# Cross attention in steps of two pairs: queries and output in three fp32r passes of 256 columns, exponentials and sums on ScalarE

## The chip, the cores and the metric

One core of a Trainium2 chip runs the whole program in one launch. The metric is the device time of that core in microseconds (us); the time before is the median of three runs, and a profiled execution of its own comes with it. Engines are called PE (TensorE, with its weight loads PEld), ACT (ScalarE), DVE (VectorE), POOL (GpSimd) and SP (which issues DMAs).

## The reference

64 batches of 64 tokens with 128 features. The layer-normed tokens are the queries ("latents") of a cross attention with 16 heads of 64 over 128 keys: the 64 tokens of a second input `ctx` and the 64 latents themselves. Its output is gated by a tanh and added to x. Then two layers follow, each of them a local attention and a gated MLP.

```
xn, ln = layer_norm(ctx), layer_norm(layer_norm(x))
q  = (ln @ Wq) * 64**-0.5                       # 16 heads of 64
k, v = split(concat([xn, ln], axis=1) @ Wkv)    # 128 keys
sim = where(mask, -max, q @ k.T)                # per head 64 x 128
x1 = x + tanh(g_xattn) * (softmax(sim) @ v @ Wout + bout)
y  = layer_norm(x1)
for l in range(2):  y = local_attention_and_mlp(y, l)
out = x1 + tanh(g_ffn) * y
```

Everything is float32. The weights are folded per head before the loop: A = Wq Wk^T and B = Wv Wout (128x128 each), so that scores are (ln A) k^T and the output is the sum over heads of (P k) B.

## The kernel before, in words

There are 32 pairs of batches. A **unit** is one batch and eight heads, so a pair has four units and the cross attention 128; `uu` numbers the units of a pair, and n = 4t + uu all of them. The five engines run programs of their own, written out by hand, and wait for each other by semaphores alone; each engine takes its instructions in the order written. The loop bodies below (`body`) are that order: in every unit each engine does one piece of work for the current unit and pieces of older units behind it.

In a unit PE makes the scores of unit n (`scores`, 4 fp32 matmuls of 128 columns and one bf16 matmul of the mask row), a quarter of the output of the pair two back (`cross_out`, 4 fp32 matmuls), transposes probabilities (`probs_transposed`, 4), makes a quarter of the next pair's queries (`queries`, 4 fp32 matmuls of 128 columns: two batches), and mixes keys with probabilities (`mixed`, 3 fp32r passes of 512 columns). The trace records an fp32 matmul as two instructions and an fp32r pass as one. The three passes are a split of fp32 numbers into a high and a low part: high x high, high x low, low x high.

DVE takes the maxima of the scores in PSUM (L930), subtracts them (L933), sums the exponentials (L938) and takes the reciprocal (L940); ACT takes the exponential in one instruction of 512 columns (L746); POOL multiplies by the reciprocal (L1267). The transposed probabilities leave PSUM in two parts, the high one by ACT (`probsT_out`, PTh, L737) and the low one by DVE (`probsT_split`, PTl, L969). ACT also takes the queries (L732) and the mixed keys (L753) out of PSUM. Once a pair, rows are normalised and keys transposed and copied (`row_stats`, `normalise`, `keys_transposed`, `keysT_out`, `keys_high`), and the output of a pair is added to x and normalised (`add_cross`, `x1_stats`, `x1_normalise`). PSUM has 8 banks: two for scores, two for queries, and one each for transposed probabilities, mixed keys, output and transposed keys.

The rest of the program (two times local attention and MLP) begins when the output of the last pair has been added (semaphore `mlp_phase_done`).

Of the kernel before, what the change touches and what calls it, by code (L numbers as in the profile page):

```python
# [108 lines left out]
def build(nc, x, ctx_t, mask, g_x, g_f, wq, wkv, wout, bout, g_media, b_media, g_latent, b_latent,  # L109
# [4 lines left out]
    with stack:  # L114
# [5 lines left out]
        def sem(name):  # L120
# [43 lines left out]
        QP = sb("QP", [P, 2, 2, XH, SEQ])
        YT = sb("YT", [P, 2, XH, 2, SEQ])
# [17 lines left out]
        Wh = sb("Wh", [P, 3 * INNER], fp32r)  # L183
        Wl = sb("Wl", [P, 3 * INNER], fp32r)
# [44 lines left out]
        nTh = sb("nTh", [P, 512], fp32r)  # L229
        nTl = sb("nTl", [P, 512], fp32r)  # L230
# [3 lines left out]
        u = sb("u", [P, 2, 3, 512])  # L234
# [143 lines left out]
        s_S, s_max, s_sub, s_exp = sem("scores"), sem("maxima"), sem("shifted"), sem("exps")  # L378
        s_sum, s_rec, s_pn = sem("sums"), sem("reciprocals"), sem("probs_normalised")
        s_PT, s_PTe = sem("probs_transposed"), sem("probsT_in_sbuf")  # L380
        s_Y, s_Ye = sem("mixed_keys"), sem("mixed_keys_in_sbuf")
# [8 lines left out]
        s_OUT, s_xa, s_x1 = sem("cross_out"), sem("cross_out_added"), sem("x1_ready")  # L390
        S_BANK, Q_BANK, PT_BANK, Y_BANK, OUT_BANK, KT_BANK = (0, 1), (2, 3), 4, 5, 6, 7
        STEPS = 4 * pairs
# [10 lines left out]
        def _(pe):  # L403
# [32 lines left out]
            def keys_transposed(t, par):  # L436
                pe.wait_ge(s_KN, t + 1)
                wait(pe, s_KTe, t)
                for b in range(2):
                    last = nc.tensor.transpose(bank[KT_BANK][:, b * KEYS:(b + 1) * KEYS],  # L440
                                               KN[:, par, b, :], ident[:, :])
                last.then_inc(s_KT, 1)

            def queries(t, par, c):
                pe.wait_ge(s_KTe, t + 1)
                wait(pe, s_Qe, 4 * t + c - 1)
                for i in range(4):
# [4 lines left out]
            def probs_transposed(n, uu):  # L452
                pe.wait_ge(s_pn, n + 1)
                wait(pe, s_PTl, n)
                for i in range(4):
                    last = nc.tensor.transpose(bank[PT_BANK][:, i * P:(i + 1) * P], Pr[:, uu, i, :], ident[:, :])  # L456
                last.then_inc(s_PT, 1)

            def scores(t, par, uu):
                n, b, half = 4 * t + uu, uu // 2, uu % 2  # L460
                pe.wait_ge(s_Qe, 4 * t + 2 * half + 2)
                pe.wait_ge(s_KTe, t + 1)
                wait(pe, s_sub, n - 1)
                for i in range(4):
                    h = 8 * half + 2 * i
                    nc.tensor.matmul(bank[S_BANK[uu % 2]][:, i * P:(i + 1) * P], QP[:, par, b, h:h + 2, :],  # L466
                                     KT[:, par, b, :], start=(i == 0), stop=False, skip_group_check=True)

                m = mask_row[:, bass.ds(2 * t + b, 1), :].to_broadcast([P, 4, SEQ])
                sv = bank[S_BANK[uu % 2]][:, :].rearrange("p (a k) -> p a k", a=4)[:, :, 0:SEQ]  # L470
# [3 lines left out]
            def mixed(t, par, uu):  # L474
                n, b = 4 * t + uu, uu // 2
                pe.wait_ge(s_PTl, n + 1)
                pe.wait_ge(s_KX, t + 1)
                wait(pe, s_Ye, n)


                for k, (l, r) in enumerate(((KXh, PTh), (KXh, PTl), (KXl, PTh))):
                    last = nc.tensor.matmul(bank[Y_BANK][:, :], l[:, par, b, :], r[:, uu % 2, :],  # L482
# [3 lines left out]
            def cross_out(t, par, quarter):  # L486
                if quarter == 0:
                    pe.wait_ge(s_Ye, 4 * t + 4)
                    wait(pe, s_xa, t)
                for h in range(4 * quarter, 4 * quarter + 4):  # L490
                    last = nc.tensor.matmul(bank[OUT_BANK][:, 0:DIM], YT[:, par, h, :, :], Bm[:, h, :],  # L491
                                            start=(h == 0), stop=(h == XH - 1))
                if quarter == 3:
                    last.then_inc(s_OUT, 1)

            pe.wait_ge(s_aa, 2)
            pe.wait_ge(s_av, 2)
            pe.wait_ge(s_ba, 2)
            pe.wait_ge(s_bv, 2)
            keys_transposed(0, 0)  # L500
            for c in range(4):
                queries(0, 0, c)
            keys_transposed(1, 1)
# [3 lines left out]
            def body(t0):  # L507
                for dt in range(2):
                    t = t0 + dt
                    par = dt  # L510
                    for uu in range(4):


                        tl, ul = (t, 0) if uu == 3 else (t - 1, uu + 1)
                        if valid(t, pairs):
                            scores(t, par, uu)
                        if valid(t - 2, pairs):
                            cross_out(t - 2, par, uu)
                        if valid(tl, pairs):
                            probs_transposed(4 * tl + ul, ul)  # L520
                        if uu == 3 and valid(t + 2, pairs):
                            keys_transposed(t + 2, par)
                        if valid(t + 1, pairs):
                            queries(t + 1, 1 - par, uu)
                        if valid(t - 1, pairs):
                            mixed(t - 1, 1 - par, uu)

            body(0)
            with pe.Fori(1, pairs // 2 - 2) as k:
                body(k * 2)  # L530
            body(pairs - 4)
            body(pairs - 2)
            body(pairs)
# [155 lines left out]
        def _(act):  # L689
# [20 lines left out]
            for g in (0, 2):  # L710
                act.wait_ge(s_pa, g + 1)
                act.activation(Am[:, g // 2:8:2, :], bank[g][:, :], ACT.Copy).then_inc(s_aa, 1)
            for g in (0, 2):
                act.wait_ge(s_pb, g + 1)
                act.activation(Bm[:, g // 2:8:2, :], bank[4 + g][:, :], ACT.Copy).then_inc(s_ba, 1)
# [5 lines left out]
            def keysT_out(t, par):  # L721
                act.wait_ge(s_KT, t + 1)
                wait(act, s_S, 4 * (t - 1))
                wait(act, s_Q, 4 * (t - 1))
# [680 lines left out]
```

## Time and profile before

| | |
|---|---|
| median of three runs | 1218.87 us (1216.74 to 1224.81) |
| profiled execution | 1211.18 us, span 1209.4 us |
| mean granted PE clock | 0.984 of full speed |
| PE, DVE, ACT, POOL busy | 93%, 84%, 56%, 60% |
| scores of the first unit begin | 32.50 us |
| scores of the last unit begin | 539.46 us |
| first matmul of the first layer's attention | 559.05 us |

How to read the profile: the page gives busy shares and the chain of work that ended last; a view by windows gives busy time in a stretch; the timeline lists instructions by start time, in microseconds from the start of the span, and merges equal neighbours (x8). The start of one instruction to the start of the next on its engine, called its **step** here, is what it costs in a row of work; its duration is longer, since the end of one overlaps the begin of the next.

### The profile page before, as it was taken

What the parts mean: (1) busy time and instruction counts of PE and PEld (TensorE: products, weight loads), DVE (VectorE), ACT (ScalarE), POOL (GpSimd) and SP (SyncE); (2) the same over time, 40 slices, a digit from 0 to 9 for tenths busy, and PEclk for the clock granted to TensorE, in tenths of its full rate; (3) what the DMA queues carried; (4) which work ended last, traced back from release to release, by engine and by line L of the source; (5) the groups of instructions that cost most, each with busy time, mean ns of one, the idle gap of its engine ahead of it and who ended that gap; (6) DMA issues with size and microseconds to landing.
All of it is one profiled execution on the core that took longest, in us unless ns stands there. A gap on an engine that the chain in (4) does not pass through costs nothing.

```text
span 1209.4 us, 32596 instructions
## 1 busy us (share of the span) xinstructions
PE 1124.5 (93%) x11224; PEld 984.4 (81%) x11224; DVE 1018.3 (84%) x2256; ACT 672.0 (56%) x1315; POOL 730.1 (60%) x920
## 2 busy tenths in 40 slices
PE   6899999999999999997899999979959999999797
PEld 5799999999999999995787777757747777777586
DVE  3899999999999999985888888848758888888596
ACT  2555555555555655553666666733336666666432
POOL 4455445555545555545888888831248888888234
PEclk8999999999999999998999999989989999999999
DMA  9300000000001000001111111100011111111001
GB/s 214 81 2 0 0 0 0 0 0 0 0 0 41 0 0 0 2 1 30 30 28 29 28 27 27 23 24 28 1 37 29 30 26 30 27 27 22 6 18 53
DMA packets 75045, 27.88 MB, mean 23 GB/s; under 512 B 56883, under 2 KB 72925, under 8 KB 74846
## 3 DMA queue, kind: packets, MB, share of 16 engines
q1 hardware_dynamic: 73244, 26.53, 9.7%
q8 instruction: 41, 0.67, 0.2%
q10 hardware_dynamic: 1730, 0.43, 0.2%
q14 instruction: 30, 0.25, 0.1%
HBM read 12.30 MB, written 2.10 MB: 12 GB/s over the span
## 4 chain that ended last, share of the span: by engine, by line
PE 70%; DVE 17%; issue 7%; ACT 2%; POOL 1%; DMA 1%; DVEq 1%; ACTq 0%; SPq 0%; POOLq 0%
PE bank L562 9%; PE bank L491 7%; PE bank L448 6%; PE bank L609 5%; PE bank L466 5%; PE bank L645 5%; PE bank L569 5%; PE bank L592 4%; PE bank L482 4%; PE bank L577 3%; PE bank L585 3%; PE bank L456 3%; PE bank L551 3%; DVE Pr L933 3%; DVE mx L930 2%
## 5 line engine op out<-in xcount | busy, mean ns | idle before, releaser
L1267 POOL TENSOR_TENSOR Pr<-Pr,rc 128x512 f32<-128x512 f32 x128 | 133.1, 1040 | 219.1 <-DVE rc L940 219.1
L737 ACT ACTIVATE PTh<-bank 128x512 fp32r<-128x512 f32 x128 | 76.4, 597 | 171.8 <-PE bank L456 171.8
L491 PE MATMUL bank<-Bm,YT 128*128 128x128 f32 x1024 | 137.5, 278 | 5.8 <-ACT YT L753 4.6
L466 PEld LDWEIGHTS bank<-KT,QP 128*128 128x128 f32 x1024 | 133.6, 191 | 10.8
L448 PE MATMUL bank<-KT,Am 128*128 128x128 f32 x1024 | 136.7, 278 | 0.5 <-ACT KT L726 0.5
L491 PEld LDWEIGHTS bank<-Bm,YT 128*128 128x128 f32 x1024 | 124.3, 192 | 13.9 <-ACT YT L753 12.5
L466 PE MATMUL bank<-KT,QP 128*128 128x128 f32 x1024 | 134.9, 275 | 0.0
L448 PEld LDWEIGHTS bank<-KT,Am 128*128 128x128 f32 x1024 | 126.0, 194 | 0.9 <-ACT KT L726 0.9
L746 ACT ACTIVATE Pr<-Pr 128x512 f32<-128x512 f32 x128 | 80.6, 629 | 47.8 <-DVE Pr L933 45.5
L795 ACT ACTIVATE Pf<-Pf 128x512 f32<-128x512 f32 x64 | 40.4, 631 | 116.1 <-DVE Pf L1054 116.1
L930 DVE TENSOR_REDUCE mx<-bank 128x4 f32<-128x512 f32 x128 | 87.8, 686 | 18.0 <-PE bank L471 13.6
L1290 POOL TENSOR_TENSOR XC<-XC 128x512 f32<-128x512 f32 x64 | 80.9, 1278 | 30.3 <-DVE XC L1042 29.5
L933 DVE TENSOR_TENSOR Pr<-bank,mx 128x512 f32<-128x512 f32 x128 | 88.5, 691 | 10.8
L969 DVE TENSOR_TENSOR PTl<-bank,PTh 128x512 fp32r<-128x512 f32 x128 | 87.1, 680 | 4.4 <-ACT PTh L737 4.0
L938 DVE TENSOR_REDUCE sm<-Pr 128x4 f32<-128x512 f32 x128 | 86.4, 675 | 0.0
L1042 DVE TENSOR_TENSOR QP<-bank,RT 128x1024 f32<-128x1024 f32 x64 | 77.7, 1220 | 9.5 <-PE bank L562 6.9
L1290 POOL TENSOR_TENSOR qr<-QP 128x512 f32<-128x512 f32 x64 | 81.0, 1280 | 3.8 <-DVE QP L1042 3.3
L1042 DVE TENSOR_TENSOR XC<-bank,RT 128x1024 f32<-128x1024 f32 x64 | 77.7, 1219 | 6.4 <-PE bank L562 4.1
L456 PE MATMUL bank<-ident,Pr 128*128 128x128 f32 x512 | 77.3, 273 | 2.5 <-DVE PTl L969 1.7
L1071 DVE TENSOR_REDUCE ssc<-XC 128x16 f32<-128x1024 f32 x64 | 77.3, 1208 | 0.0
L732 ACT ACTIVATE QP<-bank 128x512 f32<-128x512 f32 x128 | 74.7, 584 | 4.0 <-PE bank L448 4.0
L753 ACT ACTIVATE YT<-bank 128x512 f32<-128x512 f32 x128 | 75.9, 593 | 1.6 <-PE bank L482 1.1
(174 smaller groups left out, 3150.1 us busy)
## 6 DMA issues: line engine op xcount, KB each, us to landing
VX<-V SPq DMA_DIRECT2D x128, 64.0 KB, 2.2
yc<-XC SPq DMA_DIRECT2D x64, 32.0 KB
yc<-XC SPq DMA_DIRECT2D x128, 15.8 KB
XC<-in_ctx SPq DMA_DIRECT2D x1, 1664.0 KB, 20.9
XC<-in_x SPq DMA_DIRECT2D x1, 1664.0 KB, 24.1
out<-XC SPq DMA_DIRECT2D x3, 512.0 KB, 3.2
QP<-in_L_xattn_Wkv SPq DMA_DIRECT2D x1, 1024.0 KB, 7.8
XC<-in_L_ffn_wqkv SPq DMA_DIRECT2D x2, 512.0 KB, 3.8
```

What stands on the lines that cost most here:

```text
L448: last = nc.tensor.matmul(bank[Q_BANK[c % 2]][:, i * P:(i + 1) * P], Am[:, 4 * c + i, :], KT[:, par, :, SEQ:KEYS], start=True, stop=True)
L456: last = nc.tensor.transpose(bank[PT_BANK][:, i * P:(i + 1) * P], Pr[:, uu, i, :], ident[:, :])
L466: nc.tensor.matmul(bank[S_BANK[uu % 2]][:, i * P:(i + 1) * P], QP[:, par, b, h:h + 2, :], KT[:, par, b, :], start=(i == 0), stop=False, sk ...
L491: last = nc.tensor.matmul(bank[OUT_BANK][:, 0:DIM], YT[:, par, h, :, :], Bm[:, h, :], start=(h == 0), stop=(h == XH - 1))
L562: last = nc.tensor.matmul(bank[w][:, :], l[:, p, :], r[:, w * 512:(w + 1) * 512], start=(k == 0), stop=(k == 2))
L930: dve.tensor_reduce(mx[:, uu, :], sv, AX.X, ALU.max).then_inc(s_max, 1)
L933: dve.tensor_tensor(Pr[:, uu, :, :], sv, mx[:, uu, :, None].to_broadcast([P, 4, KEYS]), ALU.subtract).then_inc(s_sub, 1)
L938: dve.tensor_reduce(sm[:, uu, :], Pr[:, uu, :, :], AX.X, ALU.add).then_inc(s_sum, 1)
L969: dve.tensor_tensor(PTl[:, uu % 2, :], bank[PT_BANK][:, :], PTh[:, uu % 2, :].bitcast(fp32), ALU.subtract).then_inc(s_PTl, 1)
L1042: return dve.tensor_tensor(rab[p][:, w, :, :, :], src[:, None, :, :].to_broadcast([P, 2, FH, DH]), RT[:, w, :, None, :].to_broadcast([P, 2 ...
L1267: pool.tensor_tensor(Pr[:, uu, :, :], Pr[:, uu, :, :], rc[:, uu, :, None].to_broadcast([P, 4, KEYS]), ALU.mult).then_inc(s_pn, 1)
L1290: last = pool.tensor_tensor(qr[p][:, w, :, :].rearrange("p h (s d) -> p h s d", s=2), cos, sin, ALU.add)
```

## The change

Work goes in steps of two pairs, eight units. Of the first four units all are of heads 0 to 7 (four batches), of the last four of heads 8 to 15. Queries are made for four batches together: a unit makes two heads in three fp32r passes of 256 columns each (L458). The output is made by features, not by tokens: weights B, moving columns 4 batches x 64 latents, two heads a unit in three fp32r passes of 256 columns (L503); after two pairs a DVE copy (L969) and two transposes on PE (L512) turn it back. A and B, the latents (KLh, KLl) and the mixed keys (Yh, Yl) are therefore held in a high and a low part: ACT writes the high, DVE subtracts for the low (`latents_low`, `mixed_low`). The softmax scale goes into A.

DVE's subtraction and sum are gone: the maxima come out negated (L960), and ACT takes, from PSUM, one exponential for each 128 columns with the maximum as a bias column and the sum as an accumulator output (L772, four in a unit). The queries' bank is now one, the mixed keys have two. ACT takes the queries out first in a unit, then the exponentials, then PTh (L760) and the mixed keys (L780).

```
-                last = nc.tensor.matmul(bank[Q_BANK[c % 2]][:, i * P:(i + 1) * P], Am[:, 4 * c + i, :],
-                                        KT[:, par, :, SEQ:KEYS], start=True, stop=True)
+            for i in range(2):
+                for k, (l, r) in enumerate(((Ah, KLh), (Ah, KLl), (Al, KLh))):
+                    last = nc.tensor.matmul(bank[bk][:, i * 256:(i + 1) * 256],
+                                            l[:, 8 * hh + 2 * c + i, :], r[:, sp2, :, :], ...)
...
-                last = nc.tensor.matmul(bank[OUT_BANK][:, 0:DIM], YT[:, par, h, :, :], Bm[:, h, :], ...)
+            for h in (2 * c, 2 * c + 1):
+                for k, (l, r) in enumerate(((Bh, Yh), (Bh, Yl), (Bl, Yh))):
+                    last = nc.tensor.matmul(bank[OUT_BANK][:, 0:256], l[:, 8 * hh + h, :], r[:, hh, h, :], ...)
...
+        def out_transposed(s):                                   # PE, once in two pairs
+            for i in range(2):
+                last = nc.tensor.transpose(bank[KT_BANK][:, 256 + i * P:256 + (i + 1) * P],
+                                           outT[:, i * P:(i + 1) * P], ident[:, :])
...
         def exps(n, u4):                                         # ACT
-            act.wait_ge(s_sub, n + 1)
-            act.activation(Pr[:, uu, :, :], Pr[:, uu, :, :], ACT.Exp, scale=X_SCALE).then_inc(s_exp, 1)
+            act.wait_ge(s_max, n + 1)
+            wait(act, s_PT, n - 3)
+            for i in range(4):
+                last = act.activation(Pr[:, u4, i, :], sv[:, i, :], ACT.Exp, bias=mx[:, u4, i:i + 1],
+                                      accum_out=sm[:, u4, i:i + 1])
+            last.then_inc(s_exp, 1)
...
         def softmax_first(n, uu):                                # DVE
-            dve.tensor_reduce(mx[:, uu, :], sv, AX.X, ALU.max).then_inc(s_max, 1)
-            dve.tensor_tensor(Pr[:, uu, :, :], sv, mx[...].to_broadcast([P, 4, KEYS]), ALU.subtract)
+            dve.tensor_reduce(mx[:, uu, :], sv, AX.X, ALU.max, negate=True).then_inc(s_max, 1)
         def softmax_second(n, uu):
             dve.wait_ge(s_exp, n + 1)
-            dve.tensor_reduce(sm[:, uu, :], Pr[:, uu, :, :], AX.X, ALU.add).then_inc(s_sum, 1)
             dve.reciprocal(rc[:, uu, :], sm[:, uu, :]).then_inc(s_rec, 1)
...
+        def body(s, sp2):                                        # ACT's order in a unit
+            for u in range(8):
+                queries_out(n + 4, ...); exps(n, b4); probsT_out(n - 3, ...); mixed_out(n - 4, ...)
+                if b4 == 2: keysT_out(t + 3, ...)
+                if b4 == 1: keys_high(t + 2, ...)
...
+        def body(s, sp2):                                        # DVE's order in a unit
+            for u in range(8):
+                probsT_split(n - 4, ...)
+                if u == 0: cross_outT(s - 2)
+                if b4 == 3: latents_low(t + 3, ...)
+                softmax_first(n, b4)
+                mixed_low(n - 5, ...)
+                ...                                              # adding, statistics, normalising
+                softmax_second(n, b4)
```

(The bodies are shortened to the calls and their order; PE's order in a unit is scores, queries, probabilities transposed, mixed keys, output.)

How the order moves, at the three engines that wait for each other. ACT before, one unit, the last of a pair (Pr are the probabilities, QP the queries, YT the mixed keys):

```order
L737 ACTIVATE PTh<-bank 128x512
L746 ACTIVATE Pr<-Pr 128x512
L726 ACTIVATE KT<-bank 128x256
L732 ACTIVATE QP<-bank 128x2x256
L753 ACTIVATE YT<-bank 128x8x64
```

and now, the copies of keys at the end of one unit and the next unit:

```order
L746 ACTIVATE KT<-bank 128x256
L749 ACTIVATE KLh<-bank 128x128
L755 ACTIVATE QP<-bank 128x4x128
L772 ACTIVATE Pr,sm<-bank,mx 128x128 x4
L760 ACTIVATE PTh<-bank 128x512
L780 ACTIVATE Yh<-bank 128x8x64
```

PTh stood ahead of the exponential and now stands behind the four of them; the copies of keys (KT) got a second instruction (KLh).

DVE before, one unit:

```order
L930 TENSOR_REDUCE mx<-bank 128x4
L933 TENSOR_TENSOR Pr<-bank,mx 128x512
L938 TENSOR_REDUCE sm<-Pr 128x4
L940 RECIPROCAL rc<-sm 128x4
L969 TENSOR_TENSOR PTl<-bank,PTh 128x512
```

and now, one unit, the last of a half:

```order
L1012 TENSOR_TENSOR PTl<-bank,PTh 128x512
L982 TENSOR_TENSOR KLl<-bank,KLh 128x128
L960 TENSOR_REDUCE mx<-bank 128x4
L989 TENSOR_TENSOR Yl<-bank,Yh 128x8x64
L937 TENSOR_TENSOR V<-R 128x2
L939 TENSOR_TENSOR V<-V,MX 128x2
L941 TENSOR_SCALAR V<-V 128x2
L964 RECIPROCAL rc<-sm 128x4
```

The split PTl, which needs ACT's PTh, now stands ahead of the maxima (mx) that ACT's next exponentials need, and so does KLl in every fourth unit.

PE before, one unit ahead of the first output (KN are the keys, of which two transposes come once in a pair):

```order
L466 MATMUL bank<-KT,QP 128x128 x4
L471 MATMUL bank<-mask_row,ones 128x4x64
L456 MATMUL bank<-ident,Pr 128x128 x4
L448 MATMUL bank<-KT,Am 128x128 x4
L482 MATMUL bank<-PTh,KXh 128x512
L482 MATMUL bank<-PTl,KXh 128x512
L482 MATMUL bank<-PTh,KXl 128x512
```

and now, the queries and the output of one unit:

```order
L458 MATMUL bank<-KLh,Ah 128x256
L458 MATMUL bank<-KLl,Ah 128x256
L458 MATMUL bank<-KLh,Whl 128x256
L467 MATMUL bank<-ident,Pr 128x128 x4
L492 MATMUL bank<-PTh,KXh 128x512
L492 MATMUL bank<-PTl,KXh 128x512
L492 MATMUL bank<-PTh,KXl 128x512
L503 MATMUL bank<-Yh,Bh 128x256
L503 MATMUL bank<-Yl,Bh 128x256
L503 MATMUL bank<-Yh,Bl 128x256
```

Four fp32 matmuls of 128 columns became six passes of 256 columns, for the queries (L458, of which three of a unit's six stand here) and for the output (L503, likewise). Whl is the space in which Al, the low part of A, lies.

## Rows read from the trace of the kernel before

**Rows 1.** Page: share of the span by engine; chain that ended last.
```profile
PE 1124.5 (93%) x11224; PEld 984.4 (81%) x11224; DVE 1018.3 (84%) x2256; ACT 672.0 (56%) x1315; POOL 730.1 (60%) x920
...
PE 70%; DVE 17%; issue 7%; ACT 2%; POOL 1%; DMA 1%; DVEq 1%; ACTq 0%; SPq 0%; POOLq 0%
```
**Rows 2.** Windows: stretch, its length, busy us of PE, PEld, DVE, ACT, POOL; clock.
```profile
200.00:300.00 100.00, 99.14 (x796) 93.84 (x796) 93.39 (x239) 57.75 (x111) 53.42 (x69) 1.00 0.00 0
```
**Rows 3.** Timeline, PE, one unit: start, us, engine, line, out<-in, shapes, count.
```profile
213.15 1.05 PE L466 MATMUL bank<-KT,QP 128*128 128x128 f32 x8
214.04 0.27 PE L471 MATMUL bank<-mask_row,ones 128*128 x1
214.15 1.06 PE L491 MATMUL bank<-Bm,YT 128*128 128x128 f32 x8
215.04 0.60 PE L456 MATMUL bank<-ident,Pr 128*128 128x128 f32 x4
215.48 1.06 PE L448 MATMUL bank<-KT,Am 128*128 128x128 f32 x8
216.29 0.48 PE L482 MATMUL bank<-PTh,KXh 128*128 128x512 f32 x1
216.60 0.39 PE L482 MATMUL bank<-PTl,KXh 128*128 128x512 f32 x1
216.83 0.40 PE L482 MATMUL bank<-PTh,KXl 128*128 128x512 f32 x1
217.07 0.28 PE L466 MATMUL bank<-KT,QP 128*128 128x128 f32 x1
```
**Rows 4.** Timeline: first queries, first and last scores, last addition, first matmul behind it.
```profile
26.76 5.69 PE L448 MATMUL bank<-KT,Am 128*128 128x128 f32 x32 [0.47 <-ACT KT L726]
...
32.50 1.06 PE L466 MATMUL bank<-KT,QP 128*128 128x128 f32 x8
...
539.46 1.05 PE L466 MATMUL bank<-KT,QP 128*128 128x128 f32 x8
...
556.68 0.35 DVE L946 SCALAR_TENSOR_TENSOR X<-bank,tg,X 128x128 f32<-128x128 f32 x1 [3.14 <-PE bank L491]
...
559.05 0.50 PE L562 MATMUL bank<-Wh,hTh 128*128 128x512 f32 x1 [1.41 <-DVE hTl L1083]
```
**Rows 5.** Timeline, ACT: instructions that follow one another with no wait.
```profile
213.56 0.58 ACT L732 ACTIVATE QP<-bank 128x512 f32<-128x512 f32 x1
214.04 0.59 ACT L753 ACTIVATE YT<-bank 128x512 f32<-128x512 f32 x1
...
600.88 0.28 ACT L828 ACTIVATE hTh<-bank 128x128 fp32r<-128x128 f32 x1
601.06 0.59 ACT L833 ACTIVATE YT<-bank 128x512 f32<-128x512 f32 x1
```
**Rows 6.** Groups by form, ACT: shapes, count | busy us, mean ns | idle before.
```profile
L737 ACT ACTIVATE PTh<-bank 128x512 fp32r<-128x512 f32 x128 | 76.4, 597 | 171.8 <-PE bank L456 171.8
...
L854 ACT ACTIVATE QP<-bank,b1g 128x512 f32<-128x512 f32 x32 | 22.0, 689 | 68.6 <-PE bank L645 68.6
L828 ACT ACTIVATE hTh<-bank 128x128 fp32r<-128x128 f32 x64 | 17.7, 277 | 19.3 <-PE bank L616 15.0
...
L821 ACT ACTIVATE rl<-ss 128x16 f32<-128x16 f32 x64 | 13.3, 208 | 5.2 <-DVE ss L1073 5.2
```
**Rows 7.** Timeline, DVE: maxima, split and what follows the split.
```profile
214.92 0.68 DVE L930 TENSOR_REDUCE mx<-bank 128x4 f32<-128x512 f32 x1
...
217.22 0.69 DVE L969 TENSOR_TENSOR PTl<-bank,PTh 128x512 fp32r<-128x512 f32 x1
217.82 0.53 DVE L907 TENSOR_TENSOR V<-R 128x2 f32<-128x2 f32 x1
```
**Rows 8.** Groups, DVE: the subtraction and the sum that go.
```profile
L933 DVE TENSOR_TENSOR Pr<-bank,mx 128x512 f32<-128x512 f32 x128 | 88.5, 691 | 10.8
...
L938 DVE TENSOR_REDUCE sm<-Pr 128x4 f32<-128x512 f32 x128 | 86.4, 675 | 0.0
```

More of the change, by code:

```diff
@@ L496, in _, with cross_out @@
[L496 to L500, printed above, removed]
+            def cross_out(m, s, hh, c):
+                if c == 0:
+                    pe.wait_ge(s_Yl, m + 4)
+                    if hh == 0:
+                        wait(pe, s_oT, s)
+                for h in (2 * c, 2 * c + 1):
+                    for k, (l, r) in enumerate(((Bh, Yh), (Bh, Yl), (Bl, Yh))):
+                        last = nc.tensor.matmul(bank[OUT_BANK][:, 0:256], l[:, 8 * hh + h, :], r[:, hh, h, :],
+                                                start=(hh == 0 and h == 0 and k == 0),
+                                                stop=(hh == 1 and h == HPB - 1 and k == 2))
+                last.then_inc(s_OUT, 1)
@@ L501, in _ @@
+            keys_transposed(1, 1, 1, 0, 0)
             for c in range(4):
-                queries(0, 0, c)
-            keys_transposed(1, 1)
+                queries(c, c, 0, 0, 2, (Q_BANK, Y_BANK[0])[c % 2], c - 1)
+            pe.wait_ge(s_bv, 4)
+            keys_transposed(2, 0, KT_BANK, 0, 0)
             pe.wait_ge(s_mr, 2)
             pe.wait_ge(s_cb, 2)
[L507 to L533, printed above, removed]
+            def body(s, sp2):
+                for u in range(8):
+                    n, hh, b4, t = 8 * s + u, u // 4, u % 4, 2 * s + u // 4
+                    if valid(n, UNITS):
+                        scores(s, sp2, u)
+                    if valid(n + 4, UNITS):
+                        queries(n + 4, b4, 1 - hh, 1 - sp2 if hh else sp2, 2 * s + (4 if hh else 2),
+                                Q_BANK, n + 4)
+                    if valid(n - 3, UNITS):
+                        probs_transposed(n - 3, (u - 3) % 4)
+                    if b4 == 2 and valid(t + 3, pairs):
+                        keys_transposed(t + 3, 1 - hh, KT_BANK, t + 3, 2 * s - 2 if hh else 0)
+                    if u == 4 and valid(s - 2, SUPER):
+                        out_transposed(s - 2)
+                    if valid(n - 4, UNITS):
+                        mixed(n - 4, 2 * s - 2 + 2 * hh + b4 // 2, 2 * (sp2 if hh else 1 - sp2) + b4 // 2, b4 % 2, u % 2)
+                    if valid(n - 8, UNITS):
+                        cross_out(n - 8, s - 1, hh, b4)
@@ L536, in att_tile @@
+            body(0, 0)
+            body(1, 1)
+            with pe.Fori(1, SUPER // 2 - 1) as k:
+                body(k * 2, 0)
+                body(k * 2 + 1, 1)
+            for s in range(SUPER - 2, SUPER + 2):
+                body(s, s % 2)
             def att_tile(need, t, s4):
@@ L1029, in _ @@
             dve.wait_ge(s_xp, 16)
-            body(2)
-            with dve.Fori(2, pairs // 2 - 2) as k:
-                body(k * 2)
-            body(pairs - 4)
-            body(pairs - 2)
-            body(pairs)
-            body(pairs + 2)
+            body(2, 0)
+            body(3, 1)
+            with dve.Fori(2, SUPER // 2 - 1) as k:
+                body(k * 2, 0)
+                body(k * 2 + 1, 1)
+            for s in range(SUPER - 2, SUPER + 2):
+                body(s, s % 2)
```

426 lines of the change are left out of this document (236 added, 190 removed).

## The prediction

> **What bounds the kernel now.** I read the page first. PE is busy 93% and holds 70% of the chain that ended last, DVE 17% [rows 1]. The change touches only the cross attention, so I went to that stage by windows: in 100 us of it PE is busy 99.14, DVE 93.39, ACT 57.75 and POOL 53.42, at a clock of 1.00 (2.4 GHz) [rows 2]. PE bounds it, DVE is close behind, ACT has 42 us in 100 free. The timeline of PE then gives the parts of a unit as steps [rows 3]: scores 0.89, mask 0.11, output 0.89, transposes 0.44, queries and mixed keys together 1.59 (eight records at 0.11 are 0.89, three 512-column passes at 0.23 are 0.70). That is 3.92 from 213.15 to 217.07. Two key transposes a pair, at 0.11 like the others, add 0.055 to a unit: 3.98. The first scores begin at 32.50 and the last, 127 units on, at 539.46 [rows 4]: 3.99 a unit. So a unit costs what PE's work costs, and nothing else.
>
> **PE's part.** Removed: output and queries in fp32, 1.78 a unit. Added: twelve fp32r passes of 256 columns. No row has such a pass. Nearest are the fp32r pass of 512 columns at 0.23 and the mask, one bf16 pass of 256 columns, at 0.11 [rows 3]. Half of 0.23 is 0.115, and I take that; the ends are 0.111 (the mask, or one record of an fp32 matmul) and 0.125 (a 512-column pass has some 0.02 above 512 columns at 2.4 GHz; if that is a fixed part it stays whole). Twelve make 1.38. Added too are two transposes in eight units (0.03). Sum: 3.98 - 1.78 + 1.38 + 0.03 = **3.61** (3.56 to 3.73). Were PE still the bound, 127 x 0.38 = 48 us would go.
>
> **DVE's load falls.** The subtraction and the sum go (691 and 675 ns [rows 8], steps of about 0.60). The low part of the mixed keys comes in (like the split, step 0.60 [rows 7]), and per pair the latents' low part and half a copy, about 0.5. Per unit that is 0.6 - 0.1 = 0.5 less than 0.934 x 3.99 = 3.73, so about 3.2. DVE's load is no bound at 3.6. POOL's work is the same. SP's queue and its transfers are untouched.
>
> **ACT's load grows, by a price that no row has.** One exponential of 512 columns goes (step about 0.5); four of 128 columns with a bias column and an accumulator output come. Call the step of one of these s. From below: a copy of 128 columns from PSUM (L828) is followed 0.18 later [rows 5]; a bias column makes an instruction of 512 columns 689 ns where one without takes 597, so +0.09 [rows 6]. s is at least 0.27, with the sum for nothing. From above: the same with no overlap, 0.277 + 0.092 = 0.37, and behind it the sum as an instruction of its own with the 208 ns of the smallest one (L821) [rows 6]: 0.58. In between, a small instruction that overlaps as its neighbours do: the overlap is 0.597 - 0.48 or 0.277 - 0.18, about 0.10 [rows 5], so L821 would step 0.11. The read-out of one column is nearest to that row, and I take **s = 0.38**. ACT's unit is then queries 0.48, PTh 0.49, mixed keys 0.49, keys and latents about 0.2, and 4s = 1.52: 3.2. That fits under 3.6, but the order of the work makes it dearer.
>
> **The new ring.** ACT takes PTh of unit n-3 only behind the four exponentials of unit n. DVE's next unit begins with the split of that PTh, and only then come the maxima of unit n+1, for which ACT's next exponentials wait. One turn of this ring is one unit: 4s, PTh 0.60 [rows 6], split 0.60 (217.22 to 217.82), maxima 0.68 [rows 7], and three hand-overs of some 0.04: 4s + 2.0. In every fourth unit the split is followed by the latents' low part, for which ACT must first take the mixed keys, the keys and the latents (0.49 + 0.27 + 0.28, less the split's time): some 0.55 more, 0.14 on average. The output's copy in every eighth adds 0.05. So the ring takes 4s + 2.2, at s = 0.38 **3.72**. That is above PE's 3.61. PE waits little, because its scores and queries lie inside the ring's slack, but where units alternate between the two limits I allow 0.03 more: **3.75 a unit**.
>
> **The ends.** ACT and DVE each write four parts of A and four of B where each had two. DVE's eight at about 0.6 replace four, and the latents' low parts come before the first queries: these, at 26.76 now [rows 4], start about 2 us later. They have 24 passes of one record where there were 32 records in 5.7 us, so they take about 1.5 us less. At the end the output of two pairs needs a copy (0.4), two transposes and their hand-over (0.5), and two additions, statistics and normalisings where one stood between 556.68 and 559.05 [rows 4] (+1.5); the last 32 fp32 records of output become 24 passes (-0.8). Together +0.5 and +1.6; I take +3 for both with what I may have missed, bounds 0 and 6.
>
> **Sum.** 127 x (3.99 - 3.75) = 30.5 off, 3 on: 27.5 us less. The profiled execution took 1211.18 us (1209.4 of it span), so 1183.7. The median of the runs shown lies 7.7 above that execution. Expected median: **1191 us**. A measurement of this kernel tells about 1% (12 us) from no change, the runs of before lying 0.7% apart.
>
> **Rivals.**
> - *PE stays the bound* (s up to 0.34: ring 3.56 or less). For it: an accumulator needs no pass over data. Against it: no row shows an output that is free. 3.64 a unit, -44.5 + 3: 1177. The Trainium skill, "ScalarE: Activation LUTs", What ACT_TABLE_LOAD costs, gives an ACTIVATE with a pointer bias 280 ns + 0.833 ns a column, of which about 93 ns overlap with the next, and no price for the accumulator. By that s would be 0.294, the ring 3.38 and the time this rival's; the trace agrees on the bias (597 to 689).
> - *Even.* s between 0.42 and 0.465 puts the ring at 3.88 to 4.06, where it was: 1207 to 1231. What goes on PE turns into a wait for PTl.
> - *Slower: the ring becomes the bound above 3.99*, which is s over 0.45. It happens if the sum is an instruction of its own that waits for the exponential to drain, so that nothing overlaps: 0.37 + 0.11 = 0.48, ring 4.12, +16.5 + 3: 1238; at the upper bound 0.58, ring 4.52, +67 + 3: 1289. For it: each exponential's sum must be complete before it can be read. Against: ACT's neighbours overlap in every row of the trace. The Trainium skill, "VectorE: DVE Perf Modes", Two Vector instructions with no wait between them, says that an operation which also writes out its accumulator is two instructions, the main one and an accumulator read. If ScalarE does likewise, a unit has eight instructions of ACT in the place of one; no run here shows it yet, and the bounds above hold either way.
> - *The passes don't run as one.* If 256 columns of fp32r went like fp32 (four records' time, 0.445 a pass), a unit would be 2.2 + 5.3 = 7.6 and the time near 1670. Against it: at 512 columns a pass is one record at 0.23.
>
> **Chances.** Forecast (3.65 to 3.87 a unit, 1181 to 1207) 0.36; PE stays the bound 0.27; even 0.17; slower 0.17; passes slow 0.03. Faster by over 1%: 0.63; within 1%: 0.17; slower: 0.20. Range: down to PE's best, 3.56 a unit (-54.6 + 1: 1165), rounded up to 1168 since both ends must be best; up to s = 0.485, 1240. Outside lie about 0.03 below and 0.16 above.
>
> **What would show it.** The step from one exponential (L772) to the next is s; at 0.38 with a ring of 3.7 PE shows idle time ahead of the probabilities' transposes (L467), ended by DVE's PTl (L1012), and DVE idle ahead of L1012, ended by ACT's PTh. If s is under 0.34, PE is still busy 99% of that stage. L458 and L503 should step 0.11 to 0.125. First scores to last: 127 x 3.75 = 476 us where it was 507. The layers behind it should take what they took, 650 us from 559.05 to the end. The prediction is wrong at its root if s is over 0.45, or if PE waits for something other than PTl: the single bank of the queries, or the low part of the mixed keys (L989) ahead of the output.

## The result and the profile after

The changed kernel takes **1175.23 us** (median; 1174.04 to 1175.70), the kernel before 1221.59 (1216.74 to 1224.81, with a fourth run beside the three known ahead): ratio 0.966, 95% interval 0.961 to 0.971. The forecast was 1191. The result lies inside the stated range (1168 to 1240) but under the band of the forecast (1181 to 1207). The time that came is that of the rival *PE stays the bound* (1177), in part by luck, as shown below.

The page of the changed kernel, the busy shares by engine and the chain that ended last, against [rows 1]:

```profile
PE 1087.3 (93%) x10744; PEld 944.4 (80%) x10744; DVE 917.6 (78%) x2180; ACT 783.4 (67%) x2247; POOL 729.8 (62%) x920
...
PE 74%; ACT 9%; DVE 9%; issue 5%; POOL 1%; ACTq 1%; DVEq 0%; POOLq 0%
```

And 100 us of the cross attention (stretch, length, busy us of PE, PEld, DVE, ACT, POOL, granted clock), against [rows 2]:

```profile
200.00:300.00 100.00, 99.33 (x773) 93.58 (x772) 79.39 (x251) 85.69 (x318) 56.86 (x74) 1.00 0.00 0
```

PE is as busy as it was, though it has less to do: the stage got shorter and PE still fills it. DVE fell from 93.39 to 79.39, ACT rose from 57.75 to 85.69. DVE's 17% of the chain became 9% each for DVE and ACT.

The ends, on the timeline of PE (start, us, engine, line, out<-in, shapes, count), against [rows 4]: first scores, the start of the last scores, first matmul of the layers.

```profile
35.81 1.01 PE L476 MATMUL bank<-KT,QP 128*128 128x128 f32 x7
...
503.04 0.50 PE L476 MATMUL bank<-KT,QP 128*128 128x128 f32 x3
...
524.23 1.22 PE L580 MATMUL bank<-Whl,hTh 128*128 128x512 f32 x2 [2.04 <-DVE hTl L1149]
```

With the spans, 1209.4 and 1173.3, these divide the difference of the two profiled executions:

| stage | before | after | difference | forecast |
|---|---|---|---|---|
| to the first scores | 32.50 | 35.81 | +3.3 | +0.5 |
| first to last scores, 127 units | 506.96 | 467.23 | -39.7 | -30.5 |
| last scores to the layers | 19.59 | 21.19 | +1.6 | +1.6 |
| the layers | 650.4 | 649.1 | -1.3 | 0 |
| span | 1209.4 | 1173.3 | -36.1 | -27.5 |

The forecast's parts for the two ends are +0.5 and +1.6; its sum took +3 for both, which makes -27.5 for the span.

The medians lie 46 us apart and the profiled executions 36, because that of before (1211.18) was 10.4 under the median of its four runs (7.7 under that of the three which the prediction knew) and that of the changed kernel was at its own.

One unit on PE, against [rows 3]. The rows of L458 and L503 are the new passes, of which a unit has six each:

```profile
205.86 1.05 PE L476 MATMUL bank<-KT,QP 128*128 128x128 f32 x8
...
206.78 0.36 PE L458 MATMUL bank<-KLh,Ah 128*128 128x256 f32 x1
206.98 0.28 PE L458 MATMUL bank<-KLl,Ah 128*128 128x256 f32 x1
207.10 0.28 PE L458 MATMUL bank<-KLh,Whl 128*128 128x256 f32 x1
...
208.71 0.28 PE L503 MATMUL bank<-Yh,Bh 128*128 128x256 f32 x1
208.83 0.28 PE L503 MATMUL bank<-Yl,Bh 128*128 128x256 f32 x1
...
209.42 0.27 PE L476 MATMUL bank<-KT,QP 128*128 128x128 f32 x1
```

A plain unit takes 3.56 (205.86 to 209.42); the six passes of the output take 0.71 (208.71 to 209.42), 0.118 each. The same unit on ACT:

```profile
207.77 0.60 ACT L755 ACTIVATE QP<-bank 128x512 f32<-128x512 f32 x1 [0.37 <-PE bank L458]
208.35 0.37 ACT L772 ACTIVATE Pr<-bank,mx 128x128 f32<-128x128 f32 x1
208.62 0.19 ACT L772 ACTIVATION_READ_ACCUMULATOR Pr<-bank,mx 128x1 f32 x1
208.71 0.36 ACT L772 ACTIVATE Pr<-bank,mx 128x128 f32<-128x128 f32 x1
...
209.74 0.61 ACT L760 ACTIVATE PTh<-bank 128x512 fp32r<-128x512 f32 x1
```

The sum is an instruction of its own. It lasts 0.2 us, but overlaps on both sides: an exponential is followed by its read after 0.25 to 0.27, the read by the next exponential after 0.09. Four of the pairs take 1.39 (208.35 to 209.74), so **s = 0.347**, where the prediction took 0.38.

Not every unit is plain. Eight units take 29.81 (the first of eight, then the first of the next eight):

```profile
213.73 1.06 PE L476 MATMUL bank<-KT,QP 128*128 128x128 f32 x8
...
243.54 1.06 PE L476 MATMUL bank<-KT,QP 128*128 128x128 f32 x8
```

In these starts 3.56 and 3.78 to 3.88 take turns (two transposes more are 0.22), and only the unit from 209.42 to 213.73, and every eighth after it, takes 4.04 to 4.31. There PE waits mostly for the low part of the mixed keys, and DVE's rows show why it is late:

```profile
212.91 0.39 PE L503 MATMUL bank<-Yh,Bh 128*128 128x256 f32 x1 [0.25 <-DVE Yl L989]
```

```profile
210.56 0.69 DVE L1012 TENSOR_TENSOR PTl<-bank,PTh 128x512 fp32r<-128x512 f32 x1 [0.49 <-ACT PTh L760]
211.16 0.41 DVE L969 COPY qr<-bank 128x256 f32<-128x256 f32 x1
211.50 0.68 DVE L960 TENSOR_REDUCE mx<-bank 128x4 f32<-128x512 f32 x1
212.09 0.68 DVE L989 TENSOR_TENSOR Yl<-bank,Yh 128x512 fp32r<-128x512 f32 x1
```

The split waits for ACT's PTh, then the copy of the output stands ahead of the maxima and of Yl. Over 100:400 the waits (engine, tile, line, releaser: us in all, times, longest) say the same: DVE waits for PTh, as the prediction expected of the ring, and PE hardly waits at all, its weight loads (PEld) included.

```profile
DVE PTl L1012 <- ACT PTh L760: 22.4, 71, 0.5
...
PEld bank L503 <- DVE Yl L989: 3.0, 5, 0.6
...
PE bank L503 <- DVE Yl L989: 2.1, 10, 0.2
PEld bank L467 <- DVE PTl L1012: 0.4, 2, 0.2
```

Eight units of the kernel before, counted the same way from the start of [rows 3] at 213.15, take 32.70:

```profile
245.85 1.05 PE L466 MATMUL bank<-KT,QP 128*128 128x128 f32 x8
```

That is 4.09 a unit, above the 3.99 that the prediction took from first to last scores. The average from first to last is lower because units at both ends have less to do, on balance: in the kernel before the second unit begins 1.90 behind the first, and the three ahead of the last take 3.03 each.

The theory for the experiments: PE's work sets all units but the first of each eight; the ring through ACT and DVE lies a little behind it. The rivals: the ring sets every unit; or neither half of the change needs the other.

### The profile page after: what moved, and what is told of

Its sections match the earlier page's. It is cut to its first block, busy times and chain, and to the rows that moved or that the text cites. A ratio compares the mean times of both kernels' runs of the same rounds, so it can differ in the third digit from the quotient of the medians.

```text
span 1173.3 us, 32195 instructions
## 1 busy us (share of the span) xinstructions
PE 1087.3 (93%) x10744; PEld 944.4 (80%) x10744; DVE 917.6 (78%) x2180; ACT 783.4 (67%) x2247; POOL 729.8 (62%) x920
## 4 chain that ended last, share of the span: by engine, by line
PE 74%; ACT 9%; DVE 9%; issue 5%; POOL 1%; ACTq 1%; DVEq 0%; POOLq 0%
PE bank L580 9%; PE bank L476 7%; PE bank L503 6%; PE bank L458 6%; PE bank L627 6%; PE bank L663 5%; PE bank L492 5%; PE bank L610 5%; PE bank L587 5%; ACT Pr L772 4%; PE bank L595 4%; PE bank L603 3%; PE bank L569 3%; PE bank L467 3%; PE bank L678 2%
## 5 line engine op out<-in xcount | busy, mean ns | idle before, releaser
L772 ACT ACTIVATE Pr<-bank,mx 128x128 f32<-128x128 f32 x512 | 180.5, 369 | 9.8 <-DVE mx L960 9.6
L476 PEld LDWEIGHTS bank<-KT,QP 128*128 128x128 f32 x1024 | 125.6, 191 | 0.9 <-ACT Pr L772 0.6
L1012 DVE TENSOR_TENSOR PTl<-bank,PTh 128x512 fp32r<-128x512 f32 x128 | 88.5, 691 | 37.9 <-ACT PTh L760 37.4
L772 ACT ACTIVATION_READ_ACCUMULATOR Pr<-bank,mx 128x1 f32 x512 | 106.9, 209 | 0.0
L580 PE MATMUL bank<-Whl,hTh 128*128 128x512 f32 x256 | 90.5, 435 | 13.5 <-DVE hTl L1149 13.5
L989 DVE TENSOR_TENSOR Yl<-bank,Yh 128x512 fp32r<-128x512 f32 x128 | 87.1, 680 | 1.0 <-ACT Yh L780 1.0
L960 DVE TENSOR_REDUCE mx<-bank 128x4 f32<-128x512 f32 x128 | 87.2, 682 | 0.1
L458 PE MATMUL bank<-KLh,Ah 128*128 128x256 f32 x256 | 83.2, 325 | 1.9 <-DVE KLl L982 1.9
L467 PE MATMUL bank<-ident,Pr 128*128 128x128 f32 x512 | 78.6, 276 | 6.6 <-POOL Pr L1336 5.9
L884 ACT ACTIVATE QP<-bank,b1g 128x512 f32<-128x512 f32 (+1 forms) x48 | 32.9, 686 | 76.1 <-PE bank L663 76.1
L780 ACT ACTIVATE Yh<-bank 128x512 fp32r<-128x512 f32 x128 | 79.8, 624 | 1.3 <-PE bank L492 1.1
L760 ACT ACTIVATE PTh<-bank 128x512 fp32r<-128x512 f32 x128 | 78.5, 613 | 1.9 <-PE bank L467 1.9
L503 PE MATMUL bank<-Yh,Bh 128*128 128x256 f32 x256 | 73.8, 288 | 3.2 <-DVE Yl L989 3.0
```

Of the source, the lines that this page charges most:

```text
L458: last = nc.tensor.matmul(bank[bk][:, i * 256:(i + 1) * 256], l[:, 8 * hh + 2 * c + i, :], r[:, sp2, :, :], start=(k == 0), stop=(k == 2))
L476: nc.tensor.matmul(bank[S_BANK[u % 2]][:, i * P:(i + 1) * P], QP[:, hh, b4, 2 * i:2 * i + 2, :], KT[:, 2 * sp2 + b4 // 2, b4 % 2, :], star ...
L503: last = nc.tensor.matmul(bank[OUT_BANK][:, 0:256], l[:, 8 * hh + h, :], r[:, hh, h, :], start=(hh == 0 and h == 0 and k == 0), stop=(hh = ...
L580: last = nc.tensor.matmul(bank[w][:, :], l[:, p, :], r[:, w * 512:(w + 1) * 512], start=(k == 0), stop=(k == 2))
L772: last = act.activation(Pr[:, u4, i, :], sv[:, i, :], ACT.Exp, bias=mx[:, u4, i:i + 1], accum_out=sm[:, u4, i:i + 1])
L960: dve.tensor_reduce(mx[:, uu, :], sv, AX.X, ALU.max, negate=True).then_inc(s_max, 1)
```

## Experiments

Every first-to-last figure below is from the first to the last start of the scores in that kernel's own trace; the changed kernel has 467.2. The code shown with each is the lines of the edit that matter.

**Each half alone.** In the first kernel the exponentials, bias and sums of the change were put into the kernel before (the scale goes into A):

```diff
- act.wait_ge(s_sub, n + 1)
- act.activation(Pr[:, uu, :, :], Pr[:, uu, :, :], ACT.Exp, scale=X_SCALE).then_inc(s_exp, 1)
+ act.wait_ge(s_max, n + 1)
+ for i in range(4):
+     last = act.activation(Pr[:, uu, i, :], sv[:, i, :], ACT.Exp, bias=mx[:, uu, i:i + 1],
+                           accum_out=sm[:, uu, i:i + 1])
+ last.then_inc(s_exp, 1)
```

> The kernel before with one half of the change: exponentials, bias and sums on ScalarE; queries and output stay fp32. Theory (PE's work sets a unit of one batch and 8 heads): nothing is taken from PE, so 3.98 a unit stays, first scores to last 505 to 508 us, the time 1215 to 1225, no change, although DVE loses 1.2 us of work a unit (busy 93% to some 65%). Rival (DVE's load held PE back too): DVE's 3.73 falls to 2.5, a unit falls by the 0.06 to 0.2 that PE waited: 1195 to 1212. Rival (the new order of ACT is dearer): ACT's four exponentials delay the copies PE waits for, 4.1 to 4.3 a unit: 1235 to 1260.

Measured: 1221.10, before 1216.39, ratio 1.005 (1.002 to 1.008). First to last 514.9.

```profile
200.00:300.00 100.00, 96.83 (x781) 91.88 (x781) 54.67 (x187) 74.71 (x276) 51.66 (x67) 1.00 0.00 0
```

DVE fell from 93.39 to 54.67 and nothing was gained in all. DVE's load had held PE back a little at most: eight units of before take 32.70, PE's own work at 3.98 a unit is 31.8, so all waits together cost 0.9 in eight units. Some of that is gone here: units that took 4.08 to 4.18 before, where PE's work is 3.92, now take 3.92. But eight units take 33.37, since every fourth unit now takes 4.72 and has PE waiting for the mixed keys' copy, which stands behind four exponentials, the keys and the queries in ACT's order:

```profile
223.27 0.22 ACT L749 ACTIVATION_READ_ACCUMULATOR Pr<-bank,mx 128x1 f32 x1
223.37 0.40 ACT L726 ACTIVATE KT<-bank 128x256 f32<-128x256 f32 x1
223.63 0.63 ACT L732 ACTIVATE QP<-bank 128x512 f32<-128x512 f32 x1
224.11 0.64 ACT L758 ACTIVATE YT<-bank 128x512 f32<-128x512 f32 x1
```

```profile
224.80 1.16 PE L491 MATMUL bank<-Bm,YT 128*128 128x128 f32 x8 [0.53 <-ACT YT L758]
```

The other half, in the changed kernel (the sum and reciprocal of a unit also move, from the unit's end to behind the maxima of the next):

```diff
  dve.tensor_reduce(mx[:, uu, :], sv, AX.X, ALU.max).then_inc(s_max, 1)
+ dve.tensor_tensor(Pr[:, uu, :, :], sv, mx[:, uu, :, None].to_broadcast([P, 4, KEYS]),
+                   ALU.subtract).then_inc(s_sub, 1)
...
+ dve.tensor_reduce(sm[:, uu, :], Pr[:, uu, :, :], AX.X, ALU.add).then_inc(s_sum, 1)
  dve.reciprocal(rc[:, uu, :], sm[:, uu, :]).then_inc(s_rec, 1)
```

> The changed kernel with the softmax as before: subtraction and sum on DVE, one exponential of 512 columns on ACT. Theory: the two halves need each other. DVE's busy time of 2.96 us a unit after the change grows by 0.69 + 0.68 to 4.3, or 4.2 as steps, over the 3.64 of PE: at least 127 x 0.47 = 60 us more than the changed kernel, 1235 or slower, slower than before; up to 4.8 a unit (1315) if DVE also waits for its own maxima and for ACT. Rival (only PE's passes count): 3.73 a unit and 1175, as with the whole change.

Measured: 1305.11, ratio 1.074 (1.069 to 1.080). First to last 590.9, 4.65 a unit.

```profile
200.00:300.00 100.00, 81.16 (x580) 73.99 (x579) 92.65 (x231) 47.61 (x95) 43.29 (x56) 0.95 0.00 0
```

```profile
PE bank L467 <- DVE PTl L1013: 11.4, 11, 1.6
PE bank L503 <- DVE Yl L990: 7.3, 5, 1.8
```

DVE is the bound now (92.65 of 100) and PE waits for both of its low parts (waits between 200 and 300); PE's granted clock is 0.95 there, and what that adds was not separated. So PE's shorter work is worth 46 us only because the subtraction and the sum left DVE, and their leaving is worth nothing without it. Each half alone makes the kernel slower, by 0.5% and by 7.4%.

**The price of the sums.**

```diff
- last = act.activation(Pr[:, u4, i, :], sv[:, i, :], ACT.Exp, bias=mx[:, u4, i:i + 1],
-                       accum_out=sm[:, u4, i:i + 1])
+ last = act.activation(Pr[:, u4, i, :], sv[:, i, :], ACT.Exp, bias=mx[:, u4, i:i + 1])
```

> The changed kernel whose exponentials give no sums (the divisors are ones, so the probabilities are not normalised). The step of an exponential falls from 0.345 to 0.25 to 0.27, four by some 0.36. Theory (PE sets all units but the first of each eight, which waits for DVE's low part of the mixed keys): only that unit gains, 16 x 0.35 = 6 us: 1167 to 1171. Rival (the ring through ACT and DVE sets every unit): down to PE's floor, 3.64 a unit, 12 us or more: 1155 to 1163. If the sums cost nothing: 1175.

Measured: 1167.65, ratio 0.961 (0.956 to 0.966). First to last 456.2.

```profile
210.14 1.14 ACT L772 ACTIVATE Pr<-bank,mx 128x128 f32<-128x128 f32 x4
211.14 0.63 ACT L760 ACTIVATE PTh<-bank 128x512 fp32r<-128x512 f32 x1
```

```profile
207.73 1.06 PE L476 MATMUL bank<-KT,QP 128*128 128x128 f32 x8
...
236.99 1.06 PE L476 MATMUL bank<-KT,QP 128*128 128x128 f32 x8
```

Four exponentials with a bias and no sum take 1.00, so one takes 0.25 and a sum adds 0.097. Eight units take 29.26, and PE is busy 99.98 of 100 between 200 and 300: this is PE's own work, 3.66 a unit. The sums cost the stage 11 us and the whole kernel some 8 (the layers took 654.4 us in this execution, 5 more than in the changed kernel's, where nothing was edited), not the 4 x 0.097 x 127 = 49 that they would cost if the ring set every unit. The forecast of 3.75 a unit rested on that.

**How far behind the ring is.**

```diff
+ act.activation(px[:, u4 % 2, 0, :], sv[:, 0, :], ACT.Exp, bias=mx[:, u4, 0:1], accum_out=sx[:, u4 % 2, 0:1])
  for i in range(4):
      last = act.activation(Pr[:, u4, i, :], sv[:, i, :], ACT.Exp, ...
```

> The changed kernel with a fifth exponential of 128 columns with a sum ahead of the four, into a place that nothing reads: ACT has 0.345 more a unit. Theory (the ring of a plain unit takes 3.39 and lies 0.2 under PE's 3.56 to 3.64): it passes PE's time by 0.1 to 0.2 in every unit: 13 to 25 us more, 1188 to 1200. Rival (the ring already sets the unit): the whole 0.345, 44 us: 1219. Rival (ACT's load alone counts, 3.2 to 3.5 of 3.73): nothing, 1175 to 1178.

Measured: 1205.96, ratio 0.992 (0.987 to 0.996): 31 us over the changed kernel, outside every number given. First to last 494.5, that is 27.3 us or 0.215 a unit more.

```profile
200.00:300.00 100.00, 96.06 (x733) 88.69 (x731) 74.82 (x229) 90.44 (x349) 54.00 (x69) 1.00 0.00 1
```

```profile
PE bank L469 <- POOL Pr L1341: 1.8, 6, 0.4
PE bank L469 <- DVE PTl L1017: 1.3, 3, 0.5
```

Of the 0.345 that one more pair takes, 0.215 came through; the room behind PE is 0.13 a unit on average, not 0.2. Why it is less than the sum of its parts was not tested. The trace suggests one reason: ACT's copy of the queries stands ahead of the exponentials, and waits for PE when PE was late in the unit before:

```profile
241.28 0.60 ACT L757 ACTIVATE QP<-bank 128x512 f32<-128x512 f32 x1 [0.69 <-PE bank L460]
```

So the mechanism of the forecast is real, but it is not alone. With s raised, PE waits for what the prediction named (PTl) and, more often, for POOL's probabilities, which the ring of the prediction leaves out; the time rises steeply.

From PE's side, one pass less:

```diff
- for k, (l, r) in enumerate(((Ah, KLh), (Ah, KLl), (Al, KLh))):
+ for k, (l, r) in enumerate(((Ah, KLh), (Al, KLh))):
```

> The changed kernel without one of the three passes of the queries (the latents' low part is left out of them): 2 x 0.117 = 0.235 us a unit less of PE, which leaves 3.41. Theory: PE binds, but the ring is only some 0.1 behind (of the 0.345 of a fifth exponential 0.24 a unit came through), so 0.1 is gained and the rest becomes waits for POOL's and DVE's work: 13 us, 1160 to 1164. Rival (the ring has room): the whole 0.235, 30 us, 1145. Rival (the ring binds already): 1175.

Measured: 1163.75, ratio 0.956 (0.948 to 0.965), 11.5 us under the changed kernel; first to last 455.6, 11.6 less, where PE has 30 less to do.

```profile
200.00:300.00 100.00, 97.37 (x739) 89.45 (x738) 81.78 (x250) 88.36 (x322) 59.85 (x77) 1.00 0.00 0
```

0.09 a unit is gained and PE starts to wait. Both experiments put the work through ACT (the ring, and POOL's probabilities) about 0.1 behind PE: the stage is bounded by PE with the other engines at its heels.

**The first of eight units.** Three edits of order. The copy of the transposed output goes from DVE to ACT, where ACT waits anyway:

```diff
- dve.tensor_copy(outT, bank[OUT_BANK][:, 0:256]).then_inc(s_oT, 1)
+ wait(act, s_xa, 2 * s)
+ act.activation(outT, bank[OUT_BANK][:, 0:256], ACT.Copy).then_inc(s_oT, 1)
```

> The changed kernel with the copy of the transposed output (L969) on ACT, behind the mixed keys and ahead of the queries of the first of eight units, where ACT waits. Theory (the first of eight units, 4.10 to 4.31 where the others take 3.56 or 3.78, waits because the copy stands ahead of DVE's maxima and low part): that unit loses 0.35, 16 x 0.35 = 6 us, 1168 to 1171. Rival (ACT is the tighter half of the ring): the copy's 0.35 only moves there, 1174 to 1177, or it delays the queries, 1178 to 1182.

The low part of the latents goes behind the maxima:

```diff
- if b4 == 3 and valid(t + 3, pairs):
-     latents_low(t + 3, (2 * sp2 + hh + 3) % 4, KT_BANK)
  if valid(n, UNITS):
      softmax_first(n, b4)
+ if b4 == 3 and valid(t + 3, pairs):
+     latents_low(t + 3, (2 * sp2 + hh + 3) % 4, KT_BANK)
```

> The changed kernel with the latents' low part (L982) behind DVE's maxima in place of ahead of them. Theory (in two of eight units DVE waits for ACT's keys and latents with its maxima behind that wait, and the first of eight units inherits the delay): 0.25 to 0.35 off the first of eight units, 4 to 6 us, 1169 to 1172. Rival (the delay is made good within PE's slack): 1175.

Measured: 1171.11 (first to last 463.3) and 1172.27 (464.1): 3.9 and 3.1 off the stage, each less than expected. Then both, first with a new start too (keys and the latents' low part of the first two pairs ahead of the last part of B), and later on one chip without it, with it, and beside the changed kernel:

```diff
+ for g in range(3):
+     bh(g)
+ keysT_out(0, 0, 0, 0, 0)
+ keysT_out(1, 1, 1, 0, 0)
+ bh(3)
  keys_high(0, 0, 0, 0)
  keys_high(1, 1, 1, 0)
- keysT_out(0, 0, 0, 0, 0)
- keysT_out(1, 1, 1, 0, 0)
```

> Both of these orders together, and at the start the keys and the latents' low part of the first two pairs ahead of the last part of B. Theory: every unit then runs at PE's work, 29.2 for eight units in place of 29.8 (as with no sums), 10 us; first queries about 1 us earlier: 1163 to 1166. Rival (the two orders take away the same wait): 1168 to 1170. If PE's waits go elsewhere: 1172 to 1175.

> The changed kernel unedited, beside the two below on one chip. 1174 to 1177, its layers 648 to 651 us from the first L580 to the end.

> The copy on ACT and the low part behind the maxima together, the start as in the changed kernel. Theory: 29.3 for eight units in place of 29.8, first L580 at 514 to 517 where the changed kernel has 524: 9 us less where the layers behind run at the same clock, 1165 to 1168; where they have more stretches at 1.2 GHz (the version with the new start had 654.0 us there for 649.1) up to 5 us of it is lost, 1168 to 1172. Rival (the gains overlap): 1170 to 1172 with L580 at 519 to 520.

> The same with the new start, once more, to tell the clock's luck from the program. Theory (the program is 10 us shorter up to the layers, and the layers' clock varies by execution): first L580 at 513 to 515 again, the runs spread from 1164 to 1178, their median 1166 to 1171. Rival (the clock in the layers is set by the program ahead of it): the layers at 654 again in the profile and no run under 1166.

| kernel | median (runs) | first to last | first L580 | layers |
|---|---|---|---|---|
| changed kernel | 1175.23 (1174.04 to 1175.70) | 467.2 | 524.23 | 649.1 |
| both orders, new start | 1170.65 (1166.91 to 1177.44) | 459.5 | 513.53 | 654.0 |
| changed kernel again | 1180.08 (1172.73 to 1182.71) | 467.3 | 524.46 | 655.2 |
| both orders | 1168.77 (1166.20 to 1171.81) | 459.4 | 515.78 | 650.5 |
| both orders, new start, again | 1169.30 (1166.00 to 1174.82) | 460.2 | 516.41 | 656.6 |

Both orders together take 7.8 us off the stage, about the sum of the two alone (7.0), so they take away different waits and the rival of one wait falls. Between 200 and 300 PE is never idle:

```profile
200.00:300.00 100.00, 100.00 (x783) 94.87 (x783) 78.78 (x244) 86.80 (x323) 58.63 (x76) 1.00 0.00 0
```

This version beats both kernels. On the chip of the last three rows all its six runs (up to 1171.81) lie under all six of the changed kernel (from 1172.73), and its ratio to before is 0.958 (0.954 to 0.963) where the changed kernel has 0.966 (0.961 to 0.970). The new start brought nothing that can be told. Its first median, 1170.65, lies over the 1163 to 1166 expected, and its second L580, at 516.41, was later than expected: its first scores came at 32.61 once and at 34.78 again, against 34.93 without it.

The last column shows why runs of one program differ. The changed kernel took 649.1 us in its layers once and 655.2 another time, where 648 to 651 was expected. One stretch of the layers, first in the execution of the result, then in the later one (behind POOL's count stands the granted clock):

```profile
760.00:780.00 20.00, 14.05 (x192) 11.54 (x191) 9.22 (x32) 8.36 (x13) 4.09 (x4) 1.00 0.12 32
```

```profile
760.00:780.00 20.00, 14.13 (x183) 11.66 (x183) 7.53 (x26) 8.54 (x13) 4.26 (x5) 0.83 0.03 8
```

In the second the clock fell to 1.2 GHz for a part of a stretch that the first went through at 2.4. So the program ahead alone does not set the layers' clock: the same program gave both (the chip of the first is not known). For the version with the new start the rival is not refuted, since its two profiles (654.0 and 656.6, no run under 1166.00) meet the rival's terms.

## Why the prediction was right, and where not

- **What bounds the kernel.** Right in the main. PE bounded the kernel before, and DVE's 93% did not: taking 39 us in 100 off DVE alone gained nothing in all. But a unit did not cost PE's work "and nothing else": in the steady part it cost 4.09, of which PE's work is 3.98. The 3.99 agrees with PE's work by chance, since it averages over the cheaper units at the ends. The busy share of 99.14 does not show the difference, as recorded durations are longer than steps.
- **The unit and the average.** The forecast set a unit in the steady part (3.75) against that average (3.99). In the steady part the unit went from 4.09 to 3.73, so it came within 0.02 of the forecast, by other means: 3.66 of PE's work and 0.07 for the wait in one unit of eight, not a ring in every unit. From first to last the average went from 3.99 to 3.68. Of the 9.2 us that the stage fell below the forecast (39.7 for 30.5), 2.5 are the unit and 6.7 this mixture.
- **PE's part.** Right, a little low. 3.61 was forecast, 3.66 is PE's own work (29.26 for eight units without the sums). A pass of 256 columns takes 0.117 to 0.118 and not 0.115.
- **The exponentials' step.** This is the term that was mis-sized: 0.38 forecast, 0.347 measured. Its build-up was right (a biased exponential, and the sum as a small instruction that overlaps), but its first part was taken at 0.27 and is 0.25, and the sum at 0.11 and is 0.097. Four times 0.033 is 0.13 a unit, and that decided between two limits that lay 0.11 apart. The Trainium skill, "VectorE: DVE Perf Modes", Two Vector instructions with no wait between them, says that an operation that writes out its accumulator is two instructions; that holds here on ScalarE too: 512 exponentials come with 512 accumulator reads in the trace. The estimate of 0.294 for the exponential alone, from the Trainium skill, "ScalarE: Activation LUTs", What ACT_TABLE_LOAD costs (280 ns and 0.833 ns a column, less 93 ns of overlap), is above the 0.25 of the trace.
- **The ring.** The mechanism was right, its rank was not. With s = 0.347 the prediction's own formula, 4s + 2.2, gives 3.59, under PE's 3.61: the rival *PE stays the bound* follows. Its 1177 for 1175.23 measured is partly luck: for the profiled execution it says 1169.7, 6.0 under the 1175.70 that came, and the 7.7 carried over to the median makes that good. (The formula's 0.55 for every fourth unit is itself too large: 0.49 + 0.27 + 0.28 less the split's 0.60 is 0.44, which takes 0.03 off the ring and changes no rank at s = 0.38.) What the formula missed is that its additions do not spread: the copy of the output falls on one unit in eight and the latents' low part on two, one of them just ahead of the copy; there the delays add up and a unit takes 4.04 to 4.31, while the others run near PE's time. That costs 7.8 us, as the two orders showed.
- **What would show it.** DVE's idle time ahead of L1012 was there (22.4 us in 300), PE's ahead of L467 was not (0.4); PE was busy 99 in 100. That PE would wait for Yl ahead of the output was named as a way to be wrong; it came, in one unit of eight.
- **The ends.** The tail's +1.6 is exact, though its parts were not taken apart. The start's +0.5 came out as +3.3, of which 3.1 lie ahead of the changed part: the 64 products of the weights, which are the same in both kernels, ended at 27.56 in place of 24.46. From their end to the first scores it took 8.25 us, before 8.04, so 0.2 is left for the change. In the second profile of the changed kernel these products ended at 28.08, half of them having waited for a transfer, and the first scores came 7.92 later, at 36.00.
- **The median.** Of the 16 us between forecast and result, 8 are in the sum for the execution (1183.7 for 1175.70): the stage fell 9.2 below the forecast, the ends rose 1.9 over it. The other 8 are the distance from execution to median, which was carried over from the kernel before; the changed kernel's execution stood at its own median. Such a distance goes with one execution's clock (beside the experiments the kernel before took 1210.10 us at a mean clock of 0.984 and 1226.31 at 0.974) and says nothing of another kernel.

## What to carry to other kernels

Where two limits lie within a tenth of a microsecond of each other, price the operation that separates them from the nearest rows of the same overlap, and let the range and the chances say that the rank is open. Compare a unit with a unit and an average with an average, never one with the other. Sum a ring unit by unit and not on average: an extra in one unit of eight is a wait there, and an edit of order can take it back. And compare kernels stage by stage where one stage is untouched: here the stage moved by 7 to 8 us in every profile while the untouched layers moved by 6 with the clock.

## What the runs showed of the hardware

An ACTIVATE with an accumulator output is two instructions on ScalarE. The read lasts 0.209 us on average and adds 0.097 to the step, so a 128-column exponential with a bias takes 0.25 without its sum and 0.347 with it.

The granted clock differs between executions of one program in places that follow no edit: 649.1 or 655.2 us for the same layers. The six later runs of the changed kernel, on one chip, have mean clocks from 0.972 to 0.988 and take 1172.73 to 1182.71 us. At the start the first 32 products took 3.50 us in the profile of before, 6.51 in that of the changed kernel and 3.50 again in its later one:

```profile
14.11 3.50 PE L433 MATMUL bank<-YT 64*128 64x128 f32 x32 [0.91 <-ACT YT L709]
```

```profile
14.55 6.51 PE L440 MATMUL bank<-YT 64*128 64x128 f32 x32 [1.48 <-ACT YT L727]
21.08 6.48 PE L440 MATMUL bank<-QP,YT 64*128 64x128 f32 x32
```

```profile
15.08 3.50 PE L440 MATMUL bank<-YT 64*128 64x128 f32 x32
21.60 6.48 PE L440 MATMUL bank<-QP,YT 64*128 64x128 f32 x32 [3.03 <-DMA QP<-in_L_xattn_Wout]
```

The second 32 products took 6.48 in both profiles of the changed kernel. The granted clock of that stretch is 0.53 in the later profile, near the half that 1.2 GHz is, but 1.00 in the one of the result:

```profile
21.00:28.00 7.00, 6.40 (x32) 6.21 (x32) 6.54 (x15) 1.79 (x3) 3.56 (x6) 0.53 1.03 195
```

```profile
21.00:28.00 7.00, 6.98 (x36) 6.73 (x36) 6.71 (x17) 2.79 (x5) 3.71 (x6) 1.00 1.06 190
```

So at the start of an execution that column can miss the lower clock, and the steps tell it.

What makes the clock fall in the layers of one execution and not of another was not tried.
